# Probability tiles transposed by DMA from SBUF instead of by TensorE, with the work of each head reordered

### What does this kernel compute?

```python
# _L0_gnn_ref, called with layernorm(x), adj, adj, Wq, Wk, Wv, Wout
q = (x @ Wq).reshape(h, n, d)          # n = 2048, d = 256, h = 8
k = (x @ Wk).reshape(h, n, d)
v = (x @ Wv).reshape(h, n, d)
a = jnp.einsum('hnd,hmd->hnm', q, k) * scale
a = a + spatial_encoding + edge_encoding
a = jnp.where(mask, -1000000.0, a)     # mask: adj == 0
a = jax.nn.softmax(a, axis=-1)
a = jnp.where(mask, 0.0, a)
out = jnp.einsum('hnm,hmd->hnd', a, v)
out = out.transpose(1, 0, 2).reshape(n, h * d)
return out @ Wout

# the layer
x = x + gnn(_layernorm(x), adj, ...)
x = x + ffn(_layernorm(x))   # 2 of 8 experts, exact gelu, hidden width 1024
```

### Which lines change?

The transposes leave TensorE. ScalarE makes a float16 copy `p_hi` of the exponentials and VectorE the remainder `p_lo`, both in SBUF and in halves of 1024 columns. SyncE's queue then moves each half with a transposing DMA (128x1024 float16, 256 KB) into `pT`, four transfers per tile, each half with a semaphore of its own. `p_hi` and `p_lo` have one slot each, `pT` has two. K and Q of the next head are now projected between the weighing of tiles 13 and 14 of this head; V and `vo` are projected after the scores of tile 0. The order in the tile loop is scores of t, weighing of t-2. The weights are staged in 13 slots instead of 8, without reuse; most of Wout is loaded during head 0. The arithmetic is the same but for the transposed values: they are now split before the transposition.

```diff
+            def move_probs(u, t):
+                for half in range(2):
+                    cols, blocks = slice(half * HALF, (half + 1) * HALF), slice(half * NT // 2, (half + 1) * NT // 2)
+                    sp.wait_ge(p_hi_ready, 2 * u + half + 1)
+                    own_wait(sp)
+                    if half == 0:
+                        ge(sp, weighed, u - 1)
+                        own_wait(sp)
+                    sp.dma_start_transpose(pT[:, t % 2, 0, blocks], p_hi[:, cols]).then_inc(pT_hi_moved[t % 2][half], 16)
+                for half in range(2):
+                    cols, blocks = slice(half * HALF, (half + 1) * HALF), slice(half * NT // 2, (half + 1) * NT // 2)
+                    sp.wait_ge(p_lo_ready, 2 * u + half + 1)
+                    own_wait(sp)
+                    sp.dma_start_transpose(pT[:, t % 2, 1, blocks], p_lo[:, cols]).then_inc(pT_lo_moved[t % 2][half], 16)
...
             with sp.Fori(1, H - 1) as h:
                 sp.wait_ge(x_normed, 2 * h + 2)
                 own_wait(sp)
                 load_rows(h + 1)
-                load_bias(h)
-            load_bias(H - 1)
+                for t in range(NT):
+                    load_bias(h * NT + t, (t + 2) % NT)
+                    move_probs(h * NT + t, t)
...
-            def transpose_probs(g, par, group, last_tile=False):
-
-                if not last_tile:
-                    pe.wait_ge(pT_split, group + 1)
-                for b in range(4):
-                    mm = nc.tensor.transpose(pT_bank(g, last_tile)[:, b * P:(b + 1) * P],
-                                             logits[:, par, g * BANK + b * P:g * BANK + (b + 1) * P], ident[:])
-                mm.then_inc(pT_ready, 1)
...
+            def weigh(h, t):
+                u, slot = h * NT + t, t % 2
+                for half in range(2):
+                    pe.wait_ge(pT_hi_moved[slot][half], pT_count(8 * h, t))
+                    pe.wait_ge(pT_lo_moved[slot][half], pT_count(8 * h, t))
+                ge(pe, rows_added, u - 1)
+                if t == 0:
+                    pe.wait_ge(proj_split, h * PJ + PJ)
                 own_wait(pe)
...
+                o = bank(OUT0 + slot)
+                for b in range(NT):
+                    nc.tensor.matmul(o, pT[:, slot, 0, b], vo[:, b].rearrange("p a d -> p (a d)"),
+                                     start=(b == 0), stop=False)
+                    mm = nc.tensor.matmul(o[:, D:2 * D], pT[:, slot, 1, b], vo[:, b, 0], start=False, stop=(b == NT - 1))
+                mm.then_inc(weighed, 1)
...
+            def head(h, first, last):
+                scores(h, 0)
+                values_out(h, first)
+                scores(h, 1)
+                for t in range(2, NT):
+                    scores(h, t)
+                    weigh(h, t - 2)
+                    if t == 8 and not last:
+                        transpose_rows(XT_BANK, x_norm, 2 * h + 4)
+                if last:
+                    pe.wait_ge(logits_ready, 2 * H * NT)
+                    for g in range(6):
+                        x2_group(g)
+                else:
+                    keys_queries(h + 1, False)
+                weigh(h, NT - 2)
+                weigh(h, NT - 1)
...
-            def copy_pT(g, group, last_tile=False):
-                act.wait_ge(pT_used, group + 1)
-                act.wait_ge(pT_ready, group + 1)
-                nc.scalar.activation(pT_hi[:, g], pT_bank(g, last_tile), ACT.Copy).then_inc(pT_hi_ready, 1)
+            def probs_hi(h, t, half):
+
+                u = h * NT + t
+                if half == 0:
+                    act.wait_ge(probs_ready, u + 1)
+                    ge(act, p_lo_ready, 2 * u)
+                if t > 0:
+                    act.wait_ge(pT_hi_moved[(t - 1) % 2][half], pT_count(8 * h, t - 1))
+                else:
+                    ge(act, pT_hi_moved[1][half], 16 * 8 * h)
+                own_wait(act)
+                cols = slice(half * HALF, (half + 1) * HALF)
+                nc.scalar.activation(p_hi[:, cols], logits[:, t % 2, cols], ACT.Copy).then_inc(p_hi_ready, 1)
...
-            def split_pT(g, group, last_tile=False):
-                dve.wait_ge(pT_hi_ready, group + 1)
-                nc.vector.tensor_tensor(pT_lo[:, g], pT_bank(g, last_tile), pT_hi[:, g], ALU.subtract).then_inc(pT_split, 1)
+            def probs_lo(h, t, half):
+
+                u = h * NT + t
+                dve.wait_ge(p_hi_ready, 2 * u + half + 1)
+                if t > 0:
+                    dve.wait_ge(pT_lo_moved[(t - 1) % 2][half], pT_count(8 * h, t - 1))
+                else:
+                    ge(dve, pT_lo_moved[1][half], 16 * 8 * h)
+                own_wait(dve)
+                cols = slice(half * HALF, (half + 1) * HALF)
+                nc.vector.tensor_tensor(p_lo[:, cols], logits[:, t % 2, cols], p_hi[:, cols],
+                                        ALU.subtract).then_inc(p_lo_ready, 1)
```

More of the change, by code:

```diff
@@ L132, in graph_attention_moe @@
         x2T_hi, x2T_lo = qT_hi, qT_lo
+        b2_all = out_sum
         hid = adj_raw[:, 0, 0:2 * TOK].rearrange("p (b n) -> p b n", b=2)
+        hid_hi, hid_lo = (pT[:, 0, a].rearrange("p (s j) n -> p s (j n)", s=4) for a in range(2))
         b2_rows = adj_raw[0:1, 1, 0:TOP * D].rearrange("p (e d) -> p e d", e=TOP)
@@ L178, in graph_attention_moe @@
         probs_ready = sem("probs_ready")
[L179 to L182, removed]
+        p_hi_ready = sem("p_hi_ready")
+        p_lo_ready = sem("p_lo_ready")
+        pT_hi_moved = [[sem(f"pT_hi_moved{i}{half}") for half in range(2)] for i in range(2)]
+        pT_lo_moved = [[sem(f"pT_lo_moved{i}{half}") for half in range(2)] for i in range(2)]
+        weighed = sem("weighed")
         out_lo_ready = sem("out_lo_ready")
-        norm_steps = sem("norm_steps")
+        scale_steps = sem("scale_steps")
+        sums_made = sem("sums_made")
         rows_added = sem("rows_added")
@@ L238, in piece, with wout_piece @@
+        late = [(wout, j, min(4, H * DC - j)) for j in range(DC, H * DC, 4)]
+        NL = len(late)
+        def wout_piece(at, n, mem):
+            src = wout[at * P:(at + n) * P, :].rearrange("(j p) d -> p j d", p=P)
+            return src, mem[:, 0:n * D].rearrange("p (j d) -> p j d", j=n), wo_hi[:, at:at + n], wo_lo[:, at:at + n]
         def piece(i):
+            if i >= NW:
+                return wout_piece(late[i - NW][1], late[i - NW][2], wo_stage[:])
             w, at, n = pieces[i]
@@ L248, in piece @@
             return src, st, w_hi[:, m, :, at:at + n], w_lo[:, m, :, at:at + n]
         def piece_loaded(i):
[L251 to L256, removed]
+            return (stage_loaded[i], 16) if i < NW else (wo_loaded, 16 * (i - NW + 1))
@@ L317, in _ @@
             sp.dma_start(gb[:], gate_b.rearrange("(a e) -> a e", a=1)).then_inc(gate_loaded, 16)
+            for i in range(2):
+                store_bias(i)
+                load_adj(i + 2)
             sp.wait_ge(x_normed, 2)
             load_rows(1)
[L323 to L342, removed]
+            sp.wait_ge(w_split, NW - 1)
+            for t in range(NT):
+                if t >= NT - 2:
+                    if t == NT - 2:
+                        for k in range(2):
+                            sp.wait_ge(bias_stored[k], 8 * NT)
+                    load_bias(t, t + 2 - NT)
+                move_probs(t, t)
+                if t + 2 < NT:
+                    store_bias(t + 2)
+                if t + 4 < NT:
+                    load_adj(t + 4)
+                if 1 <= t <= NL:
+                    i = NW + t - 1
+                    if t > 1:
+                        sp.wait_ge(wo_split, t)
+                    src, st, _, _ = piece(i)
+                    sp.dma_start(st, src).then_inc(wo_loaded, 16)
             with sp.Fori(1, H - 1) as h:
@@ L392, in power, with add_adj @@
                 nc.gpsimd.tensor_tensor(ln_r[:, cols], ln_v[:, cols], minus_half[:, cols], ALU.pow).then_inc(ln_steps, 1)
+            def add_adj(t):
+                pool.wait_ge(mask_made, t + 1)
+                nc.gpsimd.tensor_tensor(by_position(bias[:, t % 2]), by_position(bias[:, t % 2]),
+                                        by_column(adj_raw[:, t % 2]), ALU.add).then_inc(bias_made, 1)
             power(slice(0, 2), 0)
[L396 to L402, removed]
+            for t in range(7):
+                add_adj(t)
+            power(slice(0, 2), 6)
+            for t in range(7, NT):
+                add_adj(t)
+            with pool.Fori(2, H) as h:
                 power(slice(0, 2), 6 * h)
-            def second_norm(pair, k, added):
-                t = 2 * pair + k
+            for t in range(NT):
+                k = t % 2
                 power(slice(k, k + 1), 6 * H + 6 * t)
-                if added:
+                if t < NT - 1:
                     pool.wait_ge(x_normed, 2 * H + 1 + t)
[L412 to L420, removed]
```

(230 more changed lines are left out.)

415 lines of the change are left out of this document (122 added, 293 removed).

### What did one profiled run look like?

One profiled execution on the slowest core, in us unless ns is written; L12 is line 12 of the kernel. 1 busy time (PEld: TensorE's weight loads), 2 busy tenths in 40 slices (PEclk: granted clock), 3 DMA queues, 4 the chain that ended last, 5 costly groups with the idle time before them and its releaser, 6 DMA issues.

```text
span 2107.3 us, 40612 instructions
## 1 busy us (share of the span) xinstructions
PE 2077.0 (99%) x13521; PEld 1363.9 (65%) x13521; DVE 1195.5 (57%) x2358; ACT 828.0 (39%) x1270; POOL 131.6 (6%) x80
## 2 busy tenths in 40 slices
PE   7999999999999999999999999999999999998999
PEld 6566676667666676667666676667666676665666
DVE  7766655555555555555555555555545556666644
ACT  5433444344433444344433343344334343334322
POOL 1444200000000000000000000000000000011200
PEclk9999999999999999999999999999999999999999
DMA  6644202221222202221222202221222102222000
GB/s 209 236 163 171 108 24 100 80 80 45 80 80 80 84 21 100 80 80 45 80 80 81 83 21 98 80 80 45 80 80 89 71 26 94 80 80 81 11 10 21
DMA packets 37278, 170.21 MB, mean 81 GB/s; under 512 B 3444, under 2 KB 15750, under 8 KB 18822
## 3 DMA queue, kind: packets, MB, share of 16 engines
q1 hardware_dynamic: 37254, 169.90, 22.3%
HBM read 151.01 MB, written 18.87 MB: 81 GB/s over the span
## 4 chain that ended last, share of the span: by engine, by line
PE 97%; DVE 2%; issue 1%; ACT 0%; POOL 0%; DVEq 0%; POOLq 0%; ACTq 0%
PE psum L530 21%; PE psum L462 18%; PE psum L464 18%; PE psum L463 18%; PE psum L532 11%; PE psum L519 11%; DVE w_parts L816 0%; DVE pT_lo L1079 0%; PE psum L471 0%; DVE wo_lo L816 0%; DVE pT_hi L1077 0%; DVE w_parts L822 0%; DVE bias L923 0%; DVE vo L878 0%; DVE vT_lo L878 0%
## 5 line engine op out<-in xcount | busy, mean ns | idle before, releaser
L530 PE MATMUL psum<-vo,pT_hi 128*128 128x512 f16 x2048 | 692.9, 379 | 0.2
L703 ACT ACTIVATE pT_hi<-psum 128x512 f16<-128x512 f32 x512 | 301.7, 594 | 784.3 <-PE psum L519 783.9
L532 PE MATMUL psum<-vo,pT_lo 128*128 128x256 f16 x2048 | 558.2, 273 | 0.0
L900 DVE TENSOR_TENSOR pT_lo<-psum,pT_hi 128x512 f16<-128x512 f32 x512 | 352.6, 690 | 356.4 <-ACT pT_hi L703 356.3
L462 PE MATMUL psum<-k_mem,q_mem 128*128 128x512 f16 x1024 | 388.5, 379 | 0.0
L463 PE MATMUL psum<-k_mem,q_mem 128*128 128x512 f16 x1024 | 388.3, 379 | 0.0
L464 PE MATMUL psum<-k_mem,q_mem 128*128 128x512 f16 x1024 | 388.3, 379 | 0.0
L530 PEld LDWEIGHTS psum<-vo,pT_hi 128*128 128x128 f16 x2048 | 200.4, 98 | 183.9 <-DVE pT_lo L900 1.6
L519 PEld LDWEIGHTS psum<-ident,logits 128*128 128x128 f32 x2048 | 253.5, 141 | 93.9 <-DVE pT_lo L900 1.9
L519 PE MATMUL psum<-ident,logits 128*128 128x128 f32 x2048 | 305.9, 273 | 0.0
L697 ACT ACTIVATE logits<-logits,negmax 128x2048 f32<-128x2048 f32 x128 | 255.4, 1995 | 63.5 <-DVE negmax L895 63.5
(11 more groups left out here) (116 smaller groups left out, 1940.3 us busy)
## 6 DMA issues: line engine op xcount, KB each, us to landing
bias<-bias_tiles SPq DMA_DIRECT2D x112, 1024.0 KB, 4.8
adj_raw<-in_adj SPq DMA_DIRECT2D x16, 1024.0 KB, 6.8
bias_tiles<-bias SPq DMA_DIRECT2D x16, 1024.0 KB, 4.8
x_raw<-in_x SPq DMA_DIRECT2D x8, 256.0 KB, 2.7
rows<-in_x SPq DMA_DIRECT2D x2, 1024.0 KB, 8.6
logits<-in_L_ffn_w SPq DMA_DIRECT2D x8, 256.0 KB, 3.7
bias<-in_L_ffn_w SPq DMA_DIRECT2D x8, 256.0 KB, 6.5
logits<-in_L_gnn_Wk SPq DMA_DIRECT2D x3, 512.0 KB, 13.4
```

Source lines behind the costliest of these rows:

```text
L530: nc.tensor.matmul(bank(OUT0 + par), pT_hi[:, g, sl], vo[:, t].rearrange("p a d -> p (a d)"), start=(t == 0), stop=False)
L532: mm = nc.tensor.matmul(bank(OUT0 + par)[:, D:2 * D], pT_lo[:, g, sl], vo[:, t, 0], start=False, stop=(t == NT - 1))
L703: nc.scalar.activation(pT_hi[:, g], pT_bank(g, last_tile), ACT.Copy).then_inc(pT_hi_ready, 1)
L900: nc.vector.tensor_tensor(pT_lo[:, g], pT_bank(g, last_tile), pT_hi[:, g], ALU.subtract).then_inc(pT_split, 1)
```

### How long did it take before?

| What | Value |
|---|---|
| Median of three runs | 2109.67 us |
| Span of the profiled execution | 2107.3 us |
| TensorE (PE) busy | 2077.0 us, 99% |
| VectorE (DVE) busy | 1195.5 us, 57% |
| ScalarE (ACT) busy | 828.0 us, 39% |
| GpSimd (POOL) busy | 131.6 us, 6% |
| Chain that ended last | PE 97%, DVE 2%, issue 1% |
| DMA | 170.21 MB, mean 81 GB/s, one queue, 22.3% of 16 engines |

### What was expected?

The prediction took TensorE to bound the tile loop: 2107 us less 225 us of transposes is 1882, plus 15 us for head 0 and 8 us for junctions of heads gives 1905 us, range 1875 to 2130 us.

### Did it help?

The kernel now needs 6.1% less time.

After the change the kernel takes 1981.59 us (median of four runs, 1980.26 to 1982.21) against 2109.69 us before: a ratio of 0.9394 with a 95% interval of 0.9381 to 0.9408, 128 us less. The prediction was 1905 us, so the direction and the range held and 77 us of the expected gain are missing.

A forecast was written before the change was run, and what follows sets the result against it.

The forecast's parts named there:

- TensorE is the limit and the float32 transposes are its time: Tile loop: TensorE bounds it at 12.1 us per tile; removing the transposes saves 1.76 us per tile, 225 us over 128 tiles.
- ScalarE and VectorE have room: Tile loop: the added float16 copy (2.0 us) and remainder leave both engines below 8 us per tile, off TensorE's path.
- VectorE's remainder "stays near" the 2.8 us of before: Tile loop: VectorE's remainder work was 4 x 0.69 = 2.8 us per tile and was to stay near that.
- A transposing DMA of 256 KB as a plain one of 0.7 us: Tile loop: four transfers at 0.7 us per 256 KB, about 5 us in a row, some 8 with bias, below 10.4.
- the bad case: Transposing DMAs hold the queue 3 us each: 15 us of DMA per tile, about 2450 us; slower by over 0.2%: 0.29.
- 15 us for head 0: Head 0: it also loads the adjacency and stores the bias and may run DMA-bound, so 15 us were added.
- a floor of 1882: Whole kernel: 2107 us less the 225 us of removed transposes gives 1882 us, with a tile floor of 10.4 us.
- 8 us that the prediction gave the junctions: Junctions of heads: 8 us were added to the forecast time for them.

### Why was the prediction right in its direction and 77 us short?

The forecast was 205 us less and the kernel gained 128. Of the 77 us between them 49 lie in head 0, which was to lose 15 us and lost 64, and 26 in the last head, which was to lose nothing; that leaves 2.

- **TensorE is the limit and the float32 transposes are its time: right.** By the trace of the kernel before they held it for 1.76 us per tile, 225 us over 128 tiles. Heads 1 to 6 became 163.5 us shorter, 27.2 each. With dummy float32 transposes put back beside 14 tiles of each head the kernel took 2130.03 us, 148.4 more; six heads of 14 x 1.76 us are 148. This is the main cause of the measured 128 us: TensorE's time in the six middle heads.
- **ScalarE and VectorE have room: the step that failed.** The prediction compared sums of work ("both engines stay below 8 us per tile", which heads 1 to 6 keep with 7.6 and 5.6) and never followed the loop that joins them: second bias half, exponential, float16 copy, subtraction, first bias half of the next tile, and what stands in VectorE's queue before its second half. Before the change, the exponential fed TensorE's transposes and this loop did not carry the subtraction of a whole tile. Now it takes 9.9 to 10.1 us in the middle heads (the distance of their early tiles, where VectorE catches up with TensorE and waits only for ScalarE in most of them), just under TensorE's 10.4. In the last head the statistics and the second normalisation of finished rows stand in it, 12.3 us per tile; with that work moved behind the second bias half the kernel took 1955.62 us, 26.0 less.
- **VectorE's remainder "stays near" the 2.8 us of before: wrong in head 0.** In the other heads it took 2.36 us per tile. But its operand moved from PSUM to SBUF. While GpSimd's 5.5 us add of the bias runs, VectorE's subtraction with two SBUF operands does not finish: 6.37 us for the two halves. That made 13.8 us per tile, with VectorE busy for nearly all of it. With the add made short the kernel took 1952.57 us, 29.0 less. By the Trainium skill ("GPSIMD Engine Reference", "1. Specifications") VectorE's instructions with two SBUF inputs contend with GpSimd; the two durations agree with that.
- **A transposing DMA of 256 KB as a plain one of 0.7 us: mis-sized.** It costs 1.55 us of all 16 engines (793 us over 512 transfers). With 1 MB of bias (2.9 us at 361 GB/s) a middle tile needs 4 x 1.55 + 2.9 = 9.1 us, which fits under 10.4; this is why the bad case, 3 us each and 2450 us, did not come. (Its sum was too low by its own terms: 3 us over 128 tiles is 384 us, which makes 2491. The range ended at 2130 and left this case out, though slower was given a chance of 0.29.) A tile of head 0 needs 6.2 + 2 x 2.9 = 12.0 us, which does not fit, and shows once GpSimd is out of the way: tiles of 10.6 to 12.3 us, with waits for the transposes, and 9.8 to 10.4 us in the kernel that also cuts the adjacency load to an eighth and moves the late Wout loads.
- **15 us for head 0: it was 64, the largest miss.** Head 0 took 273.1 us against 209.3 for a middle head. With the add short, the adjacency load cut and the late Wout loads one tile later the kernel took 1919.95 us, 61.6 less, so these three account for nearly all; head 0 itself came down by 58.1 us, to 215.0. The third of them is a wait in one in-order queue: the load of a Wout piece waited for VectorE's split of the one before, and held back transposes whose data was ready; moved by a tile alone it gave 9.6 us (1971.96 us).
- **The sum.** 1981.6 less 61.6 (head 0) and 26.0 (last head) is 1894 us, against a floor of 1882 and 8 us that the prediction gave the junctions. The two repairs were not run together. Alone the three edits of head 0 give 29.0, 4.7 and 9.6 us, 43.3 in all. How the 18 us that only the three edits of head 0 together give are shared between DMA and GpSimd stays open.

### What carries over to other kernels?

When a step leaves the limiting engine, write down the chain of dependent work that is to run beneath it, per iteration and for every variant of the loop, with its place in each in-order queue; the sum of busy time alone did not show what was lost here. Work that is not needed in that chain belongs where the engine waits for another one: moving the norm work there cost nothing and gave 26 us. Ask of each moved operation where its operands now are, and what else runs at that time in the first and the last round of the loop.

### What did the runs show of the hardware that was not expected?

- A VectorE subtraction of 128x1024 with both inputs in SBUF took 1.22 us alone, and the first of two about 5.15 us (6.37 less 1.22) beside a GpSimd add; even a 128x2 multiplication with two SBUF inputs took 5.48 us there. A subtraction with PSUM as one input did not change beside the same add (0.695 us at most).

```profile
163.34 6.43 POOL L437 TENSOR_TENSOR bias<-bias,adj_raw 128x2048 f32<-128x2048 f32 x1 [12.92 <-DVE bias L927]
...
164.32 5.48 DVE L823 TENSOR_TENSOR ln_t<-ln_r 128x2 f32<-128x2 f32 x1
```

- SBUF-to-SBUF transposing DMAs of 256 KB ran at 169 GB/s of busy time against 361 for plain transfers; each held SyncE's queue for 1.25 us in the median and landed after 3.2 to 3.4 us.
- TensorE's gaps cost twice in head 0: its granted clock was 0.92 there (0.83 between 100 and 150 us), where it was 1.00 before. After an idle time of 6.29 us the granted clock was 0.50, the lower level of 1.2 GHz, from 172 to 178 us: the weighing matmuls of 512 columns started every 0.64 us, and every 0.33 us from 178.7 us on.

```profile
172.66 0.59 PE L560 MATMUL psum<-vo,pT 128*128 128x512 f16 x1 [6.29 <-DMA pT<-p_lo]
...
175.17 0.63 PE L560 MATMUL psum<-vo,pT 128*128 128x512 f16 x1
...
175.81 0.63 PE L560 MATMUL psum<-vo,pT 128*128 128x512 f16 x1
...
178.71 0.38 PE L560 MATMUL psum<-vo,pT 128*128 128x512 f16 x1
...
179.04 0.38 PE L560 MATMUL psum<-vo,pT 128*128 128x512 f16 x1
```
